# Banded attention tower: the transposed score pair issued before the row score pair in each TensorE step

### What is the reference?

```python
sb = jnp.einsum('bhnqd,bhnkd->bhnqk', qb, kb)          # banded scores
sb = sb + bias[:, None]                                # band and edge mask
sb_flat = sb.reshape(b, H, s, 3 * w)
sg = jnp.einsum('bhsd,bhgd->bhsg', q, kg)              # score with the global key
probs = jax.nn.softmax(jnp.concatenate([sg, sb_flat], axis=-1), axis=-1)
pg = probs[..., :ng]
pb = probs[..., ng:].reshape(b, H, nb, w, 3 * w)
out = jnp.einsum('bhnqk,bhnkd->bhnqd', pb, vb).reshape(b, H, s, dh)
out = out + jnp.einsum('bhsg,bhgd->bhsd', pg, vg)
```

### What was edited?

In each step the two matmuls of the transposed scores are issued directly behind the band mask that they accumulate on, and ahead of the two matmuls of the row scores. Operands, tiles, banks, semaphores and the programs of the other engines stay as they are.

```diff
                 if has_pair(g - LAG_T):
                     tbanks = band_mask(g - LAG_T)
+                if has_pair(g - LAG_T):
+                    turned_scores(g - LAG_T, tbanks)
                 if has_pair(g):
                     n, c, i = row_pair(g)
                     j = n % 2
...
                                        stack(k_st[j], 2 * c + e, ROWS_M)[:, first_key(i):first_key(i) + width(i)],
                                        start=True, stop=True)
                         scores.filled(mm, ("s", g, e))
-                if has_pair(g - LAG_T):
-                    turned_scores(g - LAG_T, tbanks)
                 quad = quad_at(g, LOWER)
                 if quad is not None:
                     for e in range(2):
```

### What did one profiled run look like?

How to read it: one execution, slowest core, us unless ns; L and a number is a source line. 1 busy time by engine, 2 the same in 40 slices (tenths; PEclk the granted TensorE clock), 3 DMA queues, 4 the chain that set the end, 5 groups by cost and what they waited for, 6 DMA issues and landing times. The chain is left out here.

```text
span 2216.6 us, 39247 instructions
## 1 busy us (share of the span) xinstructions
PE 1930.3 (87%) x11961; PEld 1292.4 (58%) x11961; DVE 1335.1 (60%) x4492; ACT 882.6 (40%) x1964; POOL 790.8 (36%) x1118
## 2 busy tenths in 40 slices
PE   6689999999999999999988768888787279999976
PEld 4235555555555555555554546566555169999973
DVE  2345655666556665566653646867765547777757
ACT  2144444444444444443433224656453123333334
POOL 0012322333223331233321221225667735555556
PEclk7588999999999999999987866988766689999995
DMA  6433442234422444224400224532221477777653
GB/s 161 77 53 47 74 73 55 38 56 73 74 52 48 73 73 74 51 39 59 73 21 14 64 68 88 109 68 60 52 62 38 131 248 230 230 233 226 197 162 124
DMA packets 118724, 207.72 MB, mean 94 GB/s; under 512 B 25396, under 2 KB 51510, under 8 KB 117992
## 3 DMA queue, kind: packets, MB, share of 16 engines
q1 hardware_dynamic: 105000, 183.86, 37.7%
q0 software_dynamic: 10176, 17.09, 2.3%
q10 hardware_dynamic: 3344, 4.26, 0.7%
HBM read 147.63 MB, written 64.66 MB: 96 GB/s over the span
## 5 line engine op out<-in xcount | busy, mean ns | idle before, releaser
L973 DVE CUSTOM_DVE_ANT_0 tower_masked<-seam_sbank,tower_band 128x258 f32<-128x258 f32 (+1 forms) x768 | 346.3, 488 | 154.6 <-PE seam_sbank L593 144.9
L2322 POOL DMA_INDIRECT scratch_yt<-experts_y,experts_rows x190 | 185.8, 978 | 180.8 <-DVE experts_y L2464 150.0
L865 ACT ACTIVATE seam_probT<-seam_tbank 128x384 f32<-128x384 f32 (+1 forms) x384 | 146.9, 434 | 247.5 <-PE seam_tbank L544 246.0
L757 POOL TENSOR_TENSOR tower_glob<-tower_vglob,tower_pglob 128x136 f32<-128x136 f32 x96 | 39.8, 415 | 482.2 <-DVE x L996 277.1
L865 ACT ACTIVATE tower_probT<-seam_tbank 128x384 f32<-128x384 f32 (+1 forms) x384 | 146.4, 433 | 161.2 <-PE seam_tbank L544 159.1
L514 PE MATMUL seam_dbank<-tower_oxT,tower_w 96*128 96x512 f32 x384 | 193.7, 628 | 8.3 <-ACT tower_oxT L902 7.0
L593 PE MATMUL seam_sbank<-seam_k_st,seam_q_st 49*128 49x258 f32 (+1 forms) x768 | 165.5, 425 | 32.6 <-DVE tower_negmax L973 19.0
L2380 PE MATMUL experts_ybank<-experts_w,experts_hid 128*128 128x128 f32 x1520 | 185.1, 275 | 0.0
L2368 PE MATMUL experts_hbank<-experts_zT,experts_w 128*128 128x256 f32 x760 | 181.7, 382 | 1.6 <-ACT experts_zT L2404 1.6
L2380 PEld LDWEIGHTS experts_ybank<-experts_w,experts_hid 128*128 128x128 f32 x1520 | 177.2, 192 | 0.1
L2417 ACT ACTIVATE experts_hid<-experts_hbank,experts_w 128x256 f32<-128x256 f32 x190 | 79.9, 471 | 205.6 <-PE experts_hbank L2368 205.6
(11 more groups left out here) (338 smaller groups left out, 3758.1 us busy)
## 6 DMA issues: line engine op xcount, KB each, us to landing
experts_w<-ew SPq DMA_DIRECT2D x95, 578.0 KB, 4.6
scratch_qk<-seam_qk SPq DMA_DIRECT2D x64, 384.0 KB, 3.6
seam_q_st<-scratch_qk SPq DMA_DIRECT2D x96, 192.0 KB, 8.8
seam_k_st<-scratch_qk SPq DMA_DIRECT2D x96, 192.0 KB, 12.0
experts_rows<-scratch_zs SPq DMA_DIRECT2D x95, 132.0 KB
scratch_kq<-seam_qk SPq DMA_DIRECT2D x8, 1024.0 KB, 4.5
experts_res<-scratch_yt SPq DMA_DIRECT2D x8, 1024.0 KB, 6.8
seam_q_st<-scratch_kq SPq DMA_DIRECT2D x48, 128.0 KB, 4.3
```

Source lines behind the costliest of these rows:

```text
L865: turned.copied(act.activation(probT[slot(u, e)][:, 0:n], bank[:, 0:n], ACT.Exp), ("t", u, e))
L973: scores.copied(dve.tensor_tensor_reduce(masked[:, group % 2, e, at:at + width(i)], bank[:, 0:width(i)], band[:, BAND_AT[i]:BAND_AT[i] + w ...
L2322: pool.indirect_dma_start(out=a["yt"], out_offset=bass.IndirectOffsetOnAxis(ap=rows[q % ZB][:, h, E:E + 1].bitcast(U32), axis=0), in_=y[q ...
```

### How long did it take before?

| | |
|---|---|
| median of three runs | 2227.81 us (2219.63 to 2230.09) |
| profiled execution, its own time | 2218.41 us |
| its span in the profile | 2216.6 us |
| TensorE matmul busy | 1930.3 us (87%) |
| VectorE busy | 1335.1 us (60%) |
| ScalarE busy | 882.6 us (40%) |
| band-mask matmuls (L533) | first at 99.9 us, last at 1213.5 us |
| stretch 500 to 700 us: TensorE, VectorE, ScalarE busy | 193.25, 122.85, 83.72 us of 200 |
| granted TensorE clock there | 1.00 |

### What did the forecast say?

TensorE's own stream was taken as the bound where the change acts. At most about 4.6 us from the mask's waits, less about 1 us for VectorE's later start, gave roughly -4 us, from 2227.8 to 2224 us, range 2208 to 2240 us.

### Did it help?

New time over old: 0.9969, so close to no change.

The changed kernel takes 2216.76 us (median of 20 runs), the kernel before 2224.73 us (20 runs). The ratio on record is 0.9969, with a 95% interval of 0.9954 to 0.9984: 0.31% faster. (The two medians by themselves differ by 7.97 us, 0.36%, which lies in that interval.) The profiled execution of the changed kernel has a span of 2212.6 us.

What follows compares the result with a forecast made beforehand.

Steps and rivals of the forecast that it cites:

- the likeliest case: Whole kernel: time within 0.5% of before, chance 0.65, with 2224 us as the likeliest time.
- a term that had been set to nothing: Row pair in the tower: its 31 waits for VectorE's maxima, 12.1 us, should on the whole stay.
- the term on which the forecast was built: Band mask in the tower: its 21 waits for ScalarE's exponentials, 18.6 us, shrink by at most about 4.6 us.
- The exchange costs TensorE's stream nothing: TensorE in each step: row pair and transposed pair, exchanged, take the same 0.49 us together.
- The mask's waits for the exponentials shrink by up to 4.6 us, and that is the gain: Band mask: ScalarE gets its bank about 0.22 us earlier; 21 waits gain at most about 4.6 us.
- The gap from one row pair to the next holds the same work, so the row pair's waits for VectorE stay: Row pair: unchanged work between row pairs should on the whole keep the 31 waits for VectorE's maxima, 12.1 us.
- About 1 us goes back for VectorE's later start: VectorE: maxima start 0.27 us later, as does what follows them; about 1 us is taken off the gain.
- The strongest way to a slower kernel: VectorE's later start passes fully into 47 waits, 12.7 us, giving 2240 us; slower by over 0.5% had chance 0.15.
- A direct run from mask to transposed scores could shorten ScalarE's chain on other steps: ScalarE's chain on other steps: possible shortening, unsized; the reason given for faster by over 0.5% at chance 0.20.

### Why the time ended inside the range, and by another way than was forecast

The forecast was 2224 us from 2227.8 us, a gain of about 4 us, with the likeliest case within 0.5%. Measured was a gain of 0.31% (0.16 to 0.46%), about 7 us. The direction and the class (within 0.5%) held; most of the gain came from a term that had been set to nothing, while the term on which the forecast was built can't be shown to have given anything. That the time ended so near the forecast is therefore in part luck.

In each step TensorE issues a band mask, the two matmuls of the transposed scores that accumulate on it (the transposed pair) and the two of the row scores (the row pair), which the change moved behind the transposed pair. An item, one sequence in one layer, has 24 such steps. Times of steps are medians over eleven items in the middle of the tower.

**Main cause.** In two of an item's 24 steps VectorE comes late to the maxima of the step before, because it had other work first: in one the low part of the queries and the gathering of an attention output, in the other the normalisation of the global token. The row pair has to wait for the banks that these maxima read. With the transposed pair ahead, TensorE does that pair during the wait. These two steps went from 2.98 to 2.79 us and from 4.50 to 4.33 us, together 0.36 us of the 0.55 us by which an item became shorter (69.31 to 68.76 us, both repeated to 0.01 us in a second execution). When the normalisation alone was moved one step later and TensorE's order left as it was, the second of these steps went from 4.50 to 4.14 us: the wait was VectorE's work, and not the order of the two pairs in itself. For the first of the two steps the cause is read from the timelines; no run moved that work.

**"The exchange costs TensorE's stream nothing": right.** Mask, pair and pair take 0.704 us in the median of the steps without a wait in either order. Only in the steps with a wait does the new order cost something, as told below.

**"The mask's waits for the exponentials shrink by up to 4.6 us, and that is the gain": the size was right, the place wrong.** They fell from 18.6 to 14.5 us (18.0 to 13.6 us in the second executions). But all of them lie at the two ends of the tower; from 300 to 1000 us there is none in either kernel. At the ends two executions of the same kernel differ by more than that (151.5 and 156.4 us from the first mask to the 4th item before the change), so no gain there can be shown.

**"The gap from one row pair to the next holds the same work, so the row pair's waits for VectorE stay": wrong.** The gap between row pairs does stay. But in the steps with a wait the maxima don't start when the row scores are ready; they start when VectorE is through with its other work, which begins ahead of the mask and keeps its distance to it: the gathering starts 1.38 us ahead of the mask before and 1.39 us after, the normalisation 0.90 and 0.89 us. So VectorE is done at the same moment behind the mask in both kernels, and in the first of the two steps the row pair starts 0.63 us behind the mask in both. What counts is the work of TensorE between the mask and the row pair, and that grew by the transposed pair. The waits fell from 31 of 12.1 us to 6 of 4.3 us, and in the middle of the tower from 5.5 us to nothing that the view lists.

**"About 1 us goes back for VectorE's later start": not seen.** VectorE does wait longer for the row scores (144.9 us before, 172.7 us after, in the profile page's line of the maxima), but it has that time, and no step became longer by more than 0.02 us. The strongest way to a slower kernel, 47 waits growing by 0.27 us each, did not come either: the row pair's waits shrank, and the wait of the transposes for VectorE's last product stayed the same, 14.5 us before and 14.8 us after.

**"A direct run from mask to transposed scores could shorten ScalarE's chain on other steps": this came, as a minor chance that the sum left out.** Behind the exponential of the transposed scores ScalarE copies the turned x (L902) that the up-projection, a dense piece of TensorE, waits for. The kernel before, timeline around that copy:

```profile
334.97 0.39 PE L533 MATMUL seam_tbank<-tower_bandT,tower_identb 128*128 128x256 bf16 x2
...
335.95 0.87 ACT L865 ACTIVATE tower_probT<-seam_tbank 128x384 f32<-128x384 f32 x2 [0.72 <-PE seam_tbank L544]
...
336.80 1.44 ACT L902 ACTIVATE tower_oxT<-seam_dbank,tower_cols 96x512 f32<-96x512 f32 x2
...
338.49 1.96 PE L514 MATMUL seam_dbank<-tower_oxT,tower_w 96*128 96x512 f32 x4 [0.42 <-ACT tower_oxT L902]
```

The changed kernel, the same place:

```profile
334.71 0.39 PE L533 MATMUL seam_tbank<-tower_bandT,tower_identb 128*128 128x256 bf16 x2
...
335.51 0.88 ACT L865 ACTIVATE tower_probT<-seam_tbank 128x384 f32<-128x384 f32 x2 [0.55 <-PE seam_tbank L544]
...
336.36 1.44 ACT L902 ACTIVATE tower_oxT<-seam_dbank,tower_cols 96x512 f32<-96x512 f32 x2
...
338.05 1.95 PE L514 MATMUL seam_dbank<-tower_oxT,tower_w 96*128 96x512 f32 x4 [0.24 <-ACT tower_oxT L902]
```

From this mask's start the exponential begins 0.98 us later before the change and 0.80 us after, and the up-projection 3.52 and 3.34 us: the 0.18 us go through ScalarE to TensorE. This step went from 3.52 to 3.35 us from mask to mask, 0.17 us of the item's 0.55 us. It is the only clear gain by way of ScalarE, and it is read from these timelines: no run tested it apart. A further 0.04 us in another step was not traced, and some other steps differ by 0.01 us, which makes the four steps' 0.57 us the item's 0.55 us.

**Why it isn't more.** In the first of the two steps a wait of 0.32 us (the row pair 0.63 us behind the mask where 0.31 us is unhindered) could take the whole transposed pair of 0.28 us and gave 0.19 us: 0.03 us of wait is left (0.62 against 0.59 us), and a row pair that starts late takes 0.10 us more to the next piece (0.37 against 0.27 us). In the other step the wait was 0.37 us, and 0.37 - 0.09 - 0.11 = 0.17 us: with the changed order and the later normalisation together this step fell further, from 4.33 to 4.13 us, by just the rest of the wait and the late pair's extra time. Over the eleven middle items the two profiles of each kernel give 764.1 and 765.1 us before, 756.8 and 758.8 us after, 6.8 us between the means. Of these, 11 x 0.55 = 6.0 us are the steps that repeat; the rest comes from single items that took up to 1.4 us longer than the others in either kernel. 6.8 us is about the measured gain, but the interval of that gain is wide, 3.6 to 10.2 us. What the first three and the last items gained can't be told from the differences between executions, and stays open.

### What carries over to other kernels?

When an engine's program is in order, ask of each wait what the releasing engine was doing: if it was late with other work, what is moved ahead of the waiting instruction is done inside the wait and costs no time of its own, up to the length of the wait. Subtract what the late instruction then costs more: here a wait of 0.32 us gave back 0.19 us. Read waits by stage: the largest wait of the whole tower can lie at its ends, while a smaller one that returns in every item sets the time. And compare steps of the steady part from one recurring instruction to the next: here they repeat to 0.01 us, where whole executions of one kernel differ by 10 us (2216.6 and 2226.6 us).

### What did the runs show of the hardware?

With the granted clock at 1.00, two pairs of matmuls with 49 and 51 rows take less time when they stand next to each other than apart: a row pair of 386 columns holds TensorE for 0.28 us ahead of the transposed pair and 0.375 us ahead of the 128-row mask, a transposed pair of 384 columns 0.27 us behind the row pair and 0.373 us behind the mask and ahead of another piece (medians). With the mask put between the pairs the step's three parts took 0.908 instead of 0.704 us, and the kernel 3.5% longer. The Trainium skill's page "TensorEngine Tiling (Array Packing)", section Tiling Modes, states that a change of the tiling mode, and not only of the tile, drains TensorE. The 0.10 us for each separated pair would agree with it if the 49- and 51-row matmuls run in another mode than those of 96 and 128 rows, which no run here shows. But in the changed kernel's two steps with a wait, the row pair that merely started late behind the transposed pair, with no mask between them, also took 0.10 us more (0.373 against 0.27 us).

The traces show what the separated and the late pairs have in common. Where a pair follows the other in time, the loading of its weights (PEld) starts 0.12 to 0.17 us ahead of its first matmul, while the other pair still runs. With the mask between the pairs it starts 0.002 us ahead, and for the late row pair 0.031 us ahead (medians). So the 0.10 us goes along with weight loads that no longer overlap the other pair. No run changed the loading alone, so whether it is the whole cause is not shown.
